# Cross-attention with a layer norm on one core: the last tile's residual as products with a unit matrix, its mix in 256-column matmuls, its statistics from PSUM

### What does this kernel compute?

```python
Qh = (Q @ W_Q).reshape(B, Lq, H, D_K).transpose(0, 2, 1, 3)
Kh = (K @ W_K).reshape(B, Lk, H, D_K).transpose(0, 2, 1, 3)
Vh = (V @ W_V).reshape(B, Lk, H, D_V).transpose(0, 2, 1, 3)
scores = jnp.einsum('bhqd,bhkd->bhqk', Qh, Kh) / jnp.sqrt(jnp.float32(D_K))
scores = scores + jnp.triu(jnp.full((Lq, Lk), NEG_INF, jnp.float32), k=1)
attn = jax.nn.softmax(scores, axis=-1)
ctx = jnp.einsum('bhqk,bhkd->bhqd', attn, Vh)
out = ctx.transpose(0, 2, 1, 3).reshape(B, Lq, H * D_V) @ W_O
x = Q + out
mu = jnp.mean(x, axis=-1, keepdims=True)
var = jnp.mean(jnp.square(x - mu), axis=-1, keepdims=True)
return (x - mu) * jax.lax.rsqrt(var + LN_EPS) * ln_gamma + ln_beta
```

### What was edited?

For tile 31 alone, TensorE multiplies the high and low parts of the transposed x by a unit matrix, four matmuls of 128 columns, into the left half of the output bank, between the transposes of the first bank of probabilities and those of the other two. The mix of that tile then runs as 30 matmuls of 256 columns that are all summed in the same half. VectorE's two additions of the residual of that tile are gone; bn_stats and the first operation of the norm read the PSUM bank in place of `y`. The unit matrix in float32r is one copy by VectorE at the start. The transfer of tile 31's rows of x for the residual is gone too.

```diff
--- before.py
+++ after.py
@@ -128,6 +128,7 @@
         gamma = sb("gamma", [P, D], F32)
         beta = sb("beta", [P, D], F32)
         ident = sb("ident", [P, P], F32)
+        ident_r = sb("ident_r", [P, P], F32R)
         minus_half = sb("minus_half", [P, 1], F32)
         minus_one = sb("minus_one", [P, 1], F32)
         eps = sb("eps", [P, 1], F32)
@@ -164,6 +165,7 @@
 
         scored, maxed, exped, inverted, scaled = (sem(n) for n in ("scored", "maxed", "exped", "inverted", "scaled"))
         scaled_dve, last_zg, last_ready = sem("scaled_dve"), sem("last_zg"), sem("last_ready")
+        ident_set = sem("ident_set")
         xt_hi, xt_lo = sem("xt_hi"), sem("xt_lo")
         turned, pt_hi, pt_lo, mixed = sem("turned"), sem("pt_hi"), sem("pt_lo"), sem("mixed")
         y_first, y_added, bn_done, stats_done = sem("y_first"), sem("y_added"), sem("bn_done"), sem("stats_done")
@@ -275,7 +277,7 @@
                 for par in range(2):
                     step(half, par)
             for par in range(2):
-                step(HALVES - 2, par, more_xt=False)
+                step(HALVES - 2, par, more_xt=False, more_res=par == 0)
             for par in range(2):
                 step(HALVES - 1, par, more_xt=False, more_res=False, very_last=par == 1)
             for par in range(2):
@@ -420,6 +422,25 @@
                                                 start=(s == HI and c == 0), stop=(s == LO and c == NC - 1))
                 last.then_inc(mixed, 1)
 
+            def add_rows(par):
+
+                pe.wait_ge(ident_set, 1)
+                pe.wait_ge(y_added, B * T - 2)
+                for c in range(ND):
+                    for s in (HI, LO):
+                        nc.tensor.matmul(o_bank[par][:, c * P:(c + 1) * P], xt[par][:, s, c, :], ident_r[:],
+                                         start=(c == 0 and s == HI), stop=False)
+
+            def mix_last(n, par):
+
+                for s, m in PASSES:
+                    for c in range(NC):
+                        if c % 4 == 0 and m == HI:
+                            pe.wait_ge(pt_hi if s == HI else pt_lo, NT * n + c // 4 + 1)
+                        last = nc.tensor.matmul(o_bank[par][:, 0:D], pt[par][:, s, c, :], vo[:, m, c, :],
+                                                start=False, stop=(s == LO and c == NC - 1))
+                last.then_inc(mixed, 1)
+
             def step(half, par, b, after_vo=None, with_scores=True):
 
                 n = 2 * half + par
@@ -427,9 +448,14 @@
                     pe.wait_ge(xt_lo, n + 2)
                     scores_bank(n + 1, 1 - par, 0, b)
                     scores_bank(n + 1, 1 - par, 1, b)
-                turn(n, par, after_vo=after_vo, very_last=not with_scores)
-                if with_scores:
-                    scores_bank(n + 1, 1 - par, 2, b)
+                if not with_scores:
+                    turn(n, par, banks=range(1), very_last=True)
+                    add_rows(par)
+                    turn(n, par, banks=range(1, NT), very_last=True)
+                    mix_last(n, par)
+                    return
+                turn(n, par, after_vo=after_vo)
+                scores_bank(n + 1, 1 - par, 2, b)
                 mix(n, par, after_vo)
 
             def first_step():
@@ -654,6 +680,8 @@
         def _(dve):
             nc.vector.memset(probs[0][:, HK:HKP], 0.0)
             nc.vector.memset(probs[1][:, HK:HKP], 0.0).then_inc(zeroed, 1)
+            dve.wait_ge(consts, 2)
+            nc.vector.tensor_copy(ident_r[:], ident[:]).then_inc(ident_set, 1)
 
             def minus_hi(out_lo, value, hi):
                 return nc.vector.tensor_tensor(out_lo, value, hi.bitcast(F32), ALU.subtract)
@@ -759,7 +787,7 @@
 
                 dve.wait_ge(out_sent[0], 16)
                 dve.wait_ge(stats_done, n + 1)
-                nc.vector.scalar_tensor_tensor(zg_last[:], y[par][:], mean_var[:, par, 0:1], gamma[:],
+                nc.vector.scalar_tensor_tensor(zg_last[:], o_bank[par][:, 0:D], mean_var[:, par, 0:1], gamma[:],
                                                ALU.subtract, ALU.mult).then_inc(last_zg, 1)
                 dve.wait_ge(last_zg, 1)
                 dve.wait_ge(ln_rstd, n + 1)
@@ -828,7 +856,8 @@
                     step(4 * b + 3, 0, with_x=False, early=lambda: last_scale(n, 1, 1), late=lambda: last_scale(n, 1, 2))
                     step(4 * b + 3, 1, with_next=False, with_x=False)
                     dve.wait_ge(out_ready, n - 1)
-                    residual(n, 4 * b + 3, 1)
+                    dve.wait_ge(mixed, n + 1)
+                    nc.vector.bn_stats(bn_raw[:, 1, :], o_bank[1][:, 0:D]).then_inc(bn_done, 1)
                     statistics(n, 1)
                     last_norm(n, 4 * b + 3, 1)
                     return
```

### What did one profiled run look like?

One profiled execution on the slowest core, in us unless ns is written; L12 is line 12 of the kernel. 1 busy time (PEld: TensorE's weight loads), 2 busy tenths in 40 slices (PEclk: granted clock), 3 DMA queues, 4 the chain that ended last, 5 costly groups with the idle time before them and its releaser, 6 DMA issues.

```text
span 304.5 us, 7366 instructions
## 1 busy us (share of the span) xinstructions
PE 296.4 (97%) x1924; PEld 270.4 (89%) x1924; DVE 218.6 (72%) x574; ACT 249.2 (82%) x1227; POOL 215.4 (71%) x331
## 2 busy tenths in 40 slices
PE   7999999999999999999999999999999999999992
PEld 8999898999999988999999998999999989999982
DVE  3777897776666996666666976666668976666684
ACT  4999798988887798888887788899885987878770
POOL 1678733988887547888885777988885576666754
PEclk9999999999999999999999999999999999999999
DMA  7950000111111011111111101111111111111000
GB/s 213 343 176 3 3 0 24 58 43 52 53 52 41 29 55 55 54 52 52 53 52 52 53 22 54 50 38 49 52 52 54 53 53 54 52 51 31 25 31 34
DMA packets 18764, 17.67 MB, mean 58 GB/s; under 512 B 1840, under 2 KB 18736, under 8 KB 18736
## 3 DMA queue, kind: packets, MB, share of 16 engines
q1 hardware_dynamic: 18736, 17.36, 18.6%
HBM read 13.16 MB, written 4.19 MB: 57 GB/s over the span
## 4 chain that ended last, share of the span: by engine, by line
PE 91%; ACT 3%; DVE 2%; issue 1%; POOL 1%; POOLq 0%; DVEq 0%
PE o_bank L419 35%; PE s_bank L388 33%; PE t_bank L407 11%; PE s_bank L299 2%; PE t_bank L299 2%; PE s_bank L305 1%; PE t_bank L328 1%; PE t_bank L375 1%; ACT probs L510 1%; PE o_bank L299 1%; ACT vo_all L494 1%; PE s_bank L328 1%; PE o_bank L375 1%; DVE neg_max L721 1%; PE o_bank L328 1%
## 5 line engine op out<-in xcount | busy, mean ns | idle before, releaser
L510 ACT ACTIVATE probs<-s_bank,neg_max 128x77 f32<-128x77 f32 x512 | 160.1, 348 | 40.6 <-DVE neg_max L721 40.4
L896 POOL TENSOR_TENSOR probs<-probs,inv_sum 128x462 f32<-128x462 f32 (+1 forms) x94 | 85.6, 923 | 54.5 <-DVE inv_sum L726 54.5
L388 PE MATMUL s_bank<-a_room,xt 128*128 128x462 f32 (+1 forms) x576 | 121.1, 355 | 0.0
L510 ACT ACTIVATION_READ_ACCUMULATOR probs<-s_bank,neg_max 128x1 f32 x512 | 116.9, 228 | 0.0
L419 PE MATMUL o_bank<-vo_room,pt 128*128 128x256 f32 (+1 forms) x640 | 115.9, 335 | 0.1
L419 PEld LDWEIGHTS o_bank<-vo_room,pt 128*128 128x128 f32 x640 | 101.3, 188 | 15.0 <-ACT pt L518 0.5
L388 PEld LDWEIGHTS s_bank<-a_room,xt 128*128 128x128 f32 x576 | 94.7, 189 | 5.8 <-issue 0.2
L721 DVE TENSOR_REDUCE neg_max<-s_bank 128x6 f32<-128x462 f32 (+1 forms) x96 | 55.4, 577 | 12.6 <-PE s_bank L388 12.0
L726 DVE RECIPROCAL inv_sum<-exp_sum 128x6 f32<-128x6 f32 (+1 forms) x96 | 17.4, 181 | 52.6 <-ACT probs L510 52.6
L659 DVE TENSOR_TENSOR pt<-t_bank,pt 128x512 fp32r<-128x512 f32 (+1 forms) x96 | 51.6, 593 | 0.0
L518 ACT ACTIVATE pt<-t_bank 128x512 fp32r<-128x512 f32 (+1 forms) x96 | 44.1, 547 | 1.1 <-PE t_bank L407 1.1
(11 more groups left out here) (95 smaller groups left out, 252.0 us busy)
## 6 DMA issues: line engine op xcount, KB each, us to landing
xt_raw<-in_x_t_dram SPq DMA_DIRECT2D x32, 128.0 KB, 2.0
x_res<-in_x_dram SPq DMA_DIRECT2D x32, 128.0 KB, 2.0
out_dram<-o_tile SPq DMA_DIRECT2D x32, 128.0 KB, 1.7
raw_k<-in_L_xattn_W_K_dram SPq DMA_DIRECT2D x4, 256.0 KB, 4.7
raw_q<-in_W_Q_t_dram SPq DMA_DIRECT2D x4, 256.0 KB, 6.3
raw_v<-in_L_xattn_W_V_dram SPq DMA_DIRECT2D x4, 256.0 KB, 6.8
raw_o<-in_L_xattn_W_O_dram SPq DMA_DIRECT2D x4, 256.0 KB, 7.3
ctx_raw<-in_ctx_t_dram SPq DMA_DIRECT2D x1, 308.0 KB, 3.1
```

The lines of the kernel that those rows point to most:

```text
L388: last = nc.tensor.matmul(s_bank[s][:, 0:hi - lo], xt[par][:, st, c, :], a_rows[:, bass.ds(a_slot(b, mv) * ND + c, 1), lo:hi].rearrange("p ...
L510: last = nc.scalar.activation(probs[par][:, h * LK:(h + 1) * LK], s_bank[s][:, (h - h0) * LK:(h - h0 + 1) * LK], ACT.Exp, bias=neg_max[:, ...
L896: nc.gpsimd.tensor_tensor(view, view, inv_sum[:, par, h0:h1].unsqueeze(2).to_broadcast([P, h1 - h0, LK]), ALU.mult).then_inc(scaled, 1)
```

### How fast was the old version?

| | |
|---|---|
| time, median of 3 runs (lowest to highest) | 306.42 us (305.94 to 309.0) |
| the profiled execution: its time, its span | 306.46 us, 304.5 us |
| granted TensorE clock, mean over the span | 0.998 of full speed |
| PE (TensorE matmul) busy | 296.4 us (97%) |
| PEld (TensorE weight load) busy | 270.4 us (89%) |
| ScalarE (ACT) busy | 249.2 us (82%) |
| VectorE (DVE) busy | 218.6 us (72%) |
| GpSimd (POOL) busy | 215.4 us (71%) |
| chain that ended last, by engine | PE 91%, ACT 3%, DVE 2%, issue 1%, POOL 1% |

### Did it help?

About level: a run takes 0.25% less time than it did.

| | before | after |
|---|---|---|
| time, median (lowest to highest), 22 runs each | 306.32 us (305.72 to 309.0) | 305.69 us (305.18 to 306.22) |
| ratio after/before, 95% interval | | 0.9975 (0.9963 to 0.9987) |
| the profiled execution: its time, its span | 306.46 us, 304.5 us | 305.70 us, 303.6 us |
| granted TensorE clock, mean over the span | 0.998 | 0.997 |

The change makes the kernel a little faster: 0.25% of 306.3 us is 0.77 us, and the interval runs from 0.40 to 1.13 us. The difference of the two medians is 0.63 us.

The account below looks back on a forecast made before the run. The prediction took the unoverlapped chain behind the last scores as the bound: -0.92 (additions) + 0.35 (mix) + 0.25 (unit products), so 0.3 us won and 306.1 us, 8 times in 10 between 305.6 and 306.9 us.

Parts of the forecast that it names:

- The additions: Last tile, behind the last mix: removing VectorE's two residual additions, 0.44 us each plus 0.02 us behind each, saves 0.92 us.
- The statistics: Last tile, behind the mix: bn_stats stays as long as it is, with no visible surcharge for reading the PSUM bank.
- The longer mix: TensorE's last mix: thirty narrow matmuls at 0.13 us make 3.8 to 3.9 us against 3.49 us, adding 0.35 us.
- The unit products: Four 128-column matmuls in TensorE's 0.33 us wait for VectorE's scaling: cost 0.1 to 0.2 us, taken as 0.25 us.
- a double price: Unit products running at twice a transpose's price would cost 0.55 us; no separate chance given.
- the norm's length: Last tile, behind the statistics: the norm's first operation stays as long when reading the bank; no change counted.
- narrow matmuls in a row: Rival in the last mix: full weight-load waits, 0.16 to 0.17 us each, help give 307.4 us; no separate chance given.
- a part of the gain lies outside the last tile: Rival to the forecast that the start's copy and the lost transfer are off the chain; no size or chance in the prediction.

### Why was the prediction right in its direction and too small in its size?

The forecast was 0.3 us of gain, 306.1 us; measured were 305.69 us, and a gain of 0.77 us by the ratio (0.40 to 1.13 us). The time lies near the lower end of the range that was given (305.6 to 306.9 us), and the gain was more than double the forecast. The pieces below are read in "the stretch": from the first transposes of the last tile to the end of VectorE's last operation, 8.43 us before and 7.70 us after in the profiled executions.

**The main cause.** The kernel is faster because the last tile's two VectorE additions, 0.92 us from the start of the first to the start of the statistics, no longer stand between TensorE's last matmul and the end, where nothing overlaps. With them left out alone, nothing put in their place and the norm reading the bank, the kernel took 305.30 us, 0.95 us (0.58 to 1.32) below the kernel before. That kernel's stretch was 7.35 us; the 0.35 us that the change as it is takes more is its longer mix (3.81 for 3.46 us).

**The additions: right.** They were forecast at 0.92 us on the chain, and the piece is gone in full. The statistics cost nothing more when they read PSUM, as forecast: 0.43 us from either place.

**The longer mix: right in size, but made of other parts.** The forecast took 0.13 us for each of thirty narrow matmuls and came to +0.35 us; the mix went from 3.49 to 3.81 us, +0.32 us. But the narrow matmuls cost 0.12 us each, and 0.20 us is a wait: the fifth of them needs ScalarE's copy of the second bank of transposes, which isn't there yet. With the unit products moved behind all transposes, just ahead of the mix, so that the mix began 0.40 us later after the first transposes, the thirty matmuls ran without a wait in 3.60 us. That the sum came out right is luck: the 1.3 us of ten narrow matmuls covers nine steps of 0.12 us and one whole record of 0.28 us, which is too much for ten, and over thirty matmuls this made up for the wait that the forecast did not have. The wide matmuls took about 0.23 us each, so 256 more columns cost about 0.11 us, at the granted clock of 1.0 that the profile shows in this stretch. By an estimate from the formula in the Trainium skill, TensorE: Matmul & The Clock Gate, LDWEIGHTS (loading the stationary operand), a weight load of 128 columns takes 128 / 1.2 = 107 ns. The trace has a record of 188 ns for one such load, but one pair of load and narrow matmul every 0.12 us, and 0.10 us per unit product, of half the columns.

**The unit products: the step that failed.** The forecast said that they take about 0.44 us, fall into a wait of 0.33 us, and so cost 0.1 to 0.2 us, or 0.55 us at a double price, and took 0.25 us. They took 0.40 us and cost nothing: the time from the last tile's first transposes to the start of its mix is 1.61 us with and without them. What failed is the size of the room. The 0.33 us is the gap between the record of the last transpose ahead of the wait and that of the first behind it, and such records overlap: four transposes add 0.44 us to the chain, but their rows are 0.60 us long. From the first weight load of the first bank's transposes to that of the second's it was 1.00 us (293.61 to 294.61 us), of which the four transposes use 0.44 us, so the room was about 0.56 us, and the products need 0.40 to 0.44 us. What ends that room is VectorE's scaling: in all six kernels the weight load of the second bank's transposes starts 0.07 to 0.08 us after the scaling ends, with the products ahead of it or without them. The transposes themselves are as long as before, 0.84 for 0.85 us. With the products moved behind the transposes the wait of 0.33 us was back and the mix began 0.40 us later, so it is their place that makes them free. The reserve for a double price had no row behind it.

**What the forecast did not have.** GpSimd's power for the last tile, which makes rstd, takes 0.55 us in place of 0.66 us, and the last operation waits for it; from the start of the statistics to the end of `o_tile` it is 2.18 us in place of 2.29 us. In all three kernels whose VectorE reads y and gamma from SBUF beside it, the power took 0.66 us for the last tile; in all three whose VectorE reads the bank and gamma it took 0.55 us, as for the other tiles. The forecast left the norm's length as it was. Its first operation kept it (0.48 us); what changed was its neighbour, a term that the forecast had put at nothing. The Trainium skill, SBUF — State Buffer, Who interferes with whom, says that a VectorE instruction with two SBUF inputs contends with a GpSimd instruction that reads SBUF. The trace agrees in the direction; it has 0.11 us of extra length where the two overlap for about 0.25 us.

**The sum again.** In the stretch: -0.92 (additions) + 0.32 (mix) + 0.00 (unit products) - 0.11 (the power) - 0.02 (end of the mix to VectorE) = -0.73 us, which the difference between 8.43 and 7.70 us is. Of the 0.4 us by which the forecast fell short in this stretch, 0.25 us is the unit products, 0.11 us the power, 0.03 us the mix, and 0.02 us the step from the mix to VectorE.

**The rivals.** That narrow matmuls in a row would take 0.16 to 0.17 us each, waiting for their own weight load in full, and the unit products 0.2 us each, did not happen: they took 0.12 and 0.10 us. The forecast had no row for either price. That a part of the gain lies outside the last tile found no support: with only the unit matrix's copy at the start and the lost transfer, the kernel took 306.55 us, ratio 1.0000 (0.9989 to 1.0011). The single addition with the narrow mix, without unit products, took 306.36 us, ratio 1.0002 (0.9987 to 1.0017), and its stretch was 0.13 us shorter than before: one addition out pays for little more than the narrow mix, and it is the second one that gains.

**What stays open.** The times alone resolve about 0.4 us; the prices of 0.1 to 0.3 us rest on one profiled execution of each kernel, though the same pieces repeat within 0.05 us between kernels. That the read of y is what lengthens the power is not shown apart from the addition that wrote y: no kernel had the one without the other. How much more work the room beside the scaling would hold was not measured. Whether the 0.20 us wait in the mix can be won by an order that does both products of a bank before it needs the next was not tried.

### What carries over to other kernels?

Behind the last matmul every operation of another engine counts in full, so moving a sum into the accumulation that is running anyway pays even if TensorE then does more, as long as the extra is smaller than what leaves (0.32 us for 0.92 us here; with one addition out it was 0.33 us for 0.46 us). Put the added matmuls where TensorE waits, and take the room from start to start of the weight loads on either side of the wait, less what the work ahead of it adds to the chain; the gap between overlapping records is smaller (here 0.33 us for about 0.56 us). A matmul split in two uses up its operands faster: look at which copy it will then wait for. For an operation that stays on the chain, look also at what runs beside it and where both read.

### What did the runs show of the hardware that was not expected?

- Six transposes had a record of 0.85 us behind a wait (0.29 to 0.33 us, in five kernels) and of 0.84 us with other matmuls right ahead of them; the 0.77 us that the chain gives in the second case is the same work, counted from the end of the matmul ahead.
- In six kernels of six the weight load for the transposes started 0.07 to 0.08 us after the end of the VectorE operation that it waited for.
- A float32r matmul of 128 columns with its own weight load took 0.10 us and one of 256 columns 0.12 us: halving the columns saves little.
- GpSimd's power of 128x1 took 0.55 us, and 0.66 us beside a VectorE operation with two inputs in SBUF, in six kernels of six.
